# Rotation loop: targets turned a turn ahead, one search for both blocks, decoding behind the second update of M

### What does this kernel compute?

```python
def step(mat, t):
    i, j, theta = t
    c, s = jnp.cos(theta), jnp.sin(theta)
    ri, rj = mat[i], mat[j]
    mat = mat.at[i].set(c * ri - s * rj)
    mat = mat.at[j].set(s * ri + c * rj)
    return (mat, None)
mat, _ = jax.lax.scan(step, jnp.eye(256), (idx_i, idx_j, rots))
x = x + xn @ mat.T + attention(xn)
x = x + experts(layernorm(x))
```

### What was edited?

The turned targets go to PSUM tile `pw` instead of the second half of `pv`, behind level 5, for turn i+2, and their copy `zx` has two buffers. `searched` does the comparisons of both blocks and one reduction over both. `matrices` builds N of both blocks, behind the first update of M. The second update comes next, then the own rows of both blocks, the decoding and the indices. The coefficients of an update are made in one instruction over two PSUM banks.

```diff
-                def zrow(i, b, zx_done=None, vs_done=None):
+                def zrow(i, b):
                     pe.wait_ge(s_par, i + 1)
-                    if zx_done is not None:
-                        pe.wait_ge(s_zx, zx_done)
-                        pe.wait_ge(s_vs, vs_done)
+                    if not (isinstance(i, int) and i == 0):
+                        pe.wait_ge(s_zx, i)
                     for x in X2:
-                        last = pe.transpose(pv[:, D + x * P:D + (x + 1) * P], par[b][:, x, Z:Z + 1].to_broadcast([P, P]), ident[:, :])
+                        last = pe.transpose(pw[:, x * P:(x + 1) * P], par[b][:, x, Z:Z + 1].to_broadcast([P, P]), ident[:, :])
                     last.then_inc(s_zr, 1)
 
...
+                zrow(1, 1)
 
                 def body(i, b):
                     for k in range(LEVELS):
                         for x in X2:
                             level(x, i, b, k)
                         if k == 0:
-                            zrow(i + 1, 1 - b, i + 1, i * 2 + 1)
                             chain_v(0, i, b)
                         if k == 1:
                             chain_d(0, i, b)
                         if k == 3:
-                            pe.wait_ge(s_zx, i + 2)
                             chain_v(1, i, b)
                         if k == 4:
                             chain_d(1, i, b)
+                        if k == 5:
+                            zrow(i + 2, b)
                     for x in X2:
                         n_turned(x, i + 1, 1 - b)
+                    pe.wait_ge(s_zx, i + 3)
...
-                def zrow_kept():
-                    a.activation(zx[:, :, :].rearrange("p a b -> p (a b)"), pv[:, D:2 * D], ACT.Copy).then_inc(s_zx, 1)
+                def zrow_kept(i, b):
+                    a.wait_ge(s_zr, i + 1)
+                    a.activation(zx[b][:, :, :].rearrange("p a b -> p (a b)"), pw[:, 0:D], ACT.Copy).then_inc(s_zx, 1)
 
...
-                a.wait_ge(s_zr, 1)
-                zrow_kept()
+                zrow_kept(0, 0)
                 for x in X2:
                     nt_kept(x, 0)
+                zrow_kept(1, 1)
 
                 def body(i, b):
                     for k in range(LEVELS):
@@ -333,11 +335,11 @@
                             sum_kept(x, i, k)
                         if k == 0:
                             v_kept(0, i, b)
-                            a.wait_ge(s_zr, i + 2)
-                            a.wait_ge(s_setup, i * 2 + 2)
-                            zrow_kept()
                         if k == 3:
                             v_kept(1, i, b)
+                        if k == 5:
+                            a.wait_ge(s_setup, i * 2 + 2)
+                            zrow_kept(i + 2, b)
                     for x in X2:
...
-                def found(x, i, b):
-
-                    base = i * 8 + 4 * x
-                    zrow, p, n = zx[:, x, :], par[b], nxt[b]
-                    for k, q in enumerate((Z, QO, QL)):
-                        last = v.scalar_tensor_tensor(q3[:, k, :], zrow, p[:, x, q:q + 1], zrow, ALU.is_lt, ALU.mult)
+                def searched(i, b):
+                    base = i * 5
+                    p = par[b]
+                    for x in X2:
+                        zrow = zx[b][:, x, :]
+                        for k, q in enumerate((Z, QO, QL)):
+                            last = v.scalar_tensor_tensor(q3[:, x, k, :], zrow, p[:, x, q:q + 1], zrow, ALU.is_lt, ALU.mult)
                     last.then_inc(s_dc, 1)
                     v.wait_ge(s_dc, base + 1)
-                    v.tensor_reduce(pred[x][:, :], q3[:, :, :], AX.X, ALU.max).then_inc(s_dc, 1)
+                    v.tensor_reduce(pred[:, :, :].rearrange("p x k -> p (x k)"), q3[:, :, :, :].rearrange("p x k c -> p (x k) c"), AX.X, ALU.max).then_inc(s_dc, 1)
+
+                def matrices(i, b):
+                    base = i * 5
+                    p, n = par[b], nxt[b]
                     v.wait_ge(s_dc, base + 2)
-                    v.tensor_copy(n[:, x, 2:4], p[:, x, CO:SO + 1])
-                    v.tensor_tensor(n[:, x, 0:2], pred[x][:, 0:2], p[:, x, FS:FO + 1], ALU.max).then_inc(s_dc, 1)
-                    v.wait_ge(s_dc, base + 3)
-                    v.tensor_scalar(n[:, x, 4:5], n[:, x, 0:1], p[:, x, FS:FS + 1], p[:, x, CO:CO + 1], ALU.is_equal, ALU.mult)
-                    v.tensor_scalar(e1[:, :], zrow, n[:, x, 0:1], n[:, x, 2:3], ALU.is_equal, ALU.mult)
-                    v.tensor_scalar(e2[:, :], zrow, n[:, x, 1:2], n[:, x, 3:4], ALU.is_equal, ALU.mult).then_inc(s_dc, 1)
+                    v.tensor_tensor(n[:, :, 0:2], pred[:, :, 0:2], p[:, :, FS:FO + 1], ALU.max).then_inc(s_dc, 1)
+                    v.tensor_copy(n[:, :, 2:4], p[:, :, CO:SO + 1]).then_inc(s_dc, 1)
+                    v.tensor_tensor(lasts[:, :], pred[:, :, 2], p[:, :, Z], ALU.is_equal)
                     v.wait_ge(s_dc, base + 4)
-                    v.tensor_tensor(NN[b][x][:, :], e1[:, :], e2[:, :], ALU.add).then_inc(s_setup, 1)
-                    v.wait_ge(s_setup, i * 2 + (x + 1))
-
-                def rows_of(x, b):
-
+                    v.tensor_tensor(same[:, :], n[:, :, 0], p[:, :, FS], ALU.is_equal)
+                    for x in X2:
+                        v.tensor_scalar(e1[:, x, :], zx[b][:, x, :], n[:, x, 0:1], n[:, x, 2:3], ALU.is_equal, ALU.mult)
+                        last = v.tensor_scalar(e2[:, x, :], zx[b][:, x, :], n[:, x, 1:2], n[:, x, 3:4], ALU.is_equal, ALU.mult)
+                    last.then_inc(s_dc, 1)
+                    v.wait_ge(s_dc, base + 5)
+                    v.tensor_tensor(n[:, :, 4], same[:, :], p[:, :, CO], ALU.mult)
+                    v.tensor_tensor(NB[b][:, :, :], e1[:, :, :], e2[:, :, :], ALU.add).then_inc(s_setup, 2)
+                    v.wait_ge(s_setup, i * 2 + 2)
+
+                def rows_of(b):
                     p = par[b]
-                    v.tensor_scalar(V[b][x][:, D:D + 1], pred[x][:, 2:3], p[:, x, Z:Z + 1], p[:, x, D1:D1 + 1], ALU.is_equal, ALU.mult)
-                    v.tensor_scalar(own[b][x][:, :], rowk[:, :], p[:, x, FS:FS + 1], None, ALU.is_equal).then_inc(s_own, 1)
+                    v.tensor_tensor(VB[b][:, :, D], lasts[:, :], p[:, :, D1], ALU.mult)
+                    for x in X2:
+                        v.tensor_scalar(own[b][x][:, :], rowk[:, :], p[:, x, FS:FS + 1], None, ALU.is_equal).then_inc(s_own, 1)
 
                 def m_update(x, i):
 
                     v.wait_ge(s_dl, i * 2 + (x + 1))
-                    for r in range(2):
-                        last = v.tensor_scalar(kp[:, r:r + 1], pd[r][:, D:D + 1], -1.0, 1.0, ALU.mult, ALU.add)
-                    last.then_inc(s_keep, 1)
+                    v.tensor_scalar(kp[:, :], pdb[:, :, D], -1.0, 1.0, ALU.mult, ALU.add).then_inc(s_keep, 1)
                     v.wait_ge(s_keep, i * 2 + (x + 1))
                     for r in range(2):
                         last = v.scalar_tensor_tensor(M[:, r, :], M[:, r, :], kp[:, r:r + 1], pd[r][:, 0:D], ALU.mult, ALU.add)
@@ -439,23 +448,22 @@
...
-                for x in X2:
-                    found(x, 0, 0)
-                    rows_of(x, 0)
+                searched(0, 0)
+                matrices(0, 0)
+                rows_of(0)
                 decoded(1, 1)
                 indices(2)
 
                 def body(i, b):
                     v.wait_ge(s_zx, i + 2)
                     v.wait_ge(s_R, i * 2 + 1)
-                    found(0, i + 1, 1 - b)
+                    searched(i + 1, 1 - b)
                     m_update(0, i)
-                    rows_of(0, 1 - b)
-                    found(1, i + 1, 1 - b)
+                    matrices(i + 1, 1 - b)
+                    m_update(1, i)
+                    rows_of(1 - b)
                     decoded(i + 2, b)
                     indices(i + 3)
-                    m_update(1, i)
-                    rows_of(1, 1 - b)
```

More of the change, by code:

```diff
@@ L96, in rotation_matrix @@
         nxt = [sb(f"nxt{b}", [P, 2, 5]) for b in X2]
-        zx = sb("zx", [P, 2, P])
-        q3 = sb("q3", [P, 3, P]); pred = [sb(f"pred{x}", [P, 3]) for x in X2]
-        e1 = sb("e1", [P, P]); e2 = sb("e2", [P, P])
+        zx = [sb(f"zx{b}", [P, 2, P]) for b in X2]
+        q3 = sb("q3", [P, 2, 3, P]); pred = sb("pred", [P, 2, 3]); same = sb("same", [P, 2]); lasts = sb("lasts", [P, 2])
+        e1 = sb("e1", [P, 2, P]); e2 = sb("e2", [P, 2, P])
         rowk = sb("rowk", [P, D])
-        NN = [[sb(f"N{b}{x}", [P, P]) for x in X2] for b in X2]
+        NB = [sb(f"N{b}", [P, 2, P]) for b in X2]; NN = [[t[:, x, :] for x in X2] for t in NB]
         NT = [sb(f"NT{x}", [P, P]) for x in X2]
@@ L111, in rotation_matrix @@
         M = sb("M", [P, 2, D]); kp = sb("kp", [P, 2])
-        V = [[sb(f"V{b}{x}", [P, D + 1]) for x in X2] for b in X2]
+        VB = [sb(f"V{b}", [P, 2, D + 1]) for b in X2]; V = [[t[:, x, :] for x in X2] for t in VB]
         pq = [ps(f"pq{x}") for x in X2]
         pst = [ps(f"pss{x}") for x in X2]
```

(12 more changed lines are left out.)

### What does the profiler show before the change?

How to read it: one execution, slowest core, us unless ns; L and a number is a source line. 1 busy time by engine, 2 the same in 40 slices (tenths; PEclk the granted TensorE clock), 3 DMA queues, 4 the chain that set the end, 5 groups by cost and what they waited for, 6 DMA issues and landing times. The chain is left out here.

```text
span 2467.5 us, 41887 instructions
## 1 busy us (share of the span) xinstructions
PE 2016.7 (82%) x13740; PEld 1333.4 (54%) x13740; DVE 1514.1 (61%) x3790; ACT 1113.2 (45%) x2930; POOL 745.3 (30%) x814
## 2 busy tenths in 40 slices
PE   2767888855499998999996899999993059999997
PEld 0222333322388888888885455555552026666665
DVE  5898888861588888888886555555552003444443
ACT  1645666574255555555553455555551022222221
POOL 1101111100466666666663000000001723333231
PEclk9889999988699999999998999999996579999998
DMA  2000000003300000000000111111110242222220
GB/s 85 24 17 26 30 26 28 26 17 129 132 0 0 0 0 0 0 0 0 0 0 13 47 51 51 51 51 57 54 42 24 77 144 75 82 85 82 77 67 7
DMA packets 69318, 103.89 MB, mean 42 GB/s; under 512 B 15560, under 2 KB 58253, under 8 KB 68439
## 3 DMA queue, kind: packets, MB, share of 16 engines
q1 hardware_dynamic: 48531, 71.97, 8.8%
q0 software_dynamic: 20672, 30.38, 4.3%
HBM read 57.48 MB, written 49.98 MB: 44 GB/s over the span
## 5 line engine op out<-in xcount | busy, mean ns | idle before, releaser
L986 ACT ACTIVATE st_F<-st_ps_s 125x512 f32<-125x512 f32 x400 | 206.6, 604 | 125.5 <-PE st_ps_s L924 125.5
L1277 ACT ACTIVATE at_F<-at_ps_s 128x500 f32<-128x500 f32 x400 | 202.9, 599 | 128.1 <-PE at_ps_s L1153 128.1
L1647 PE MATMUL ex_y<-ex_w,ex_hT 128*128 128x256 f32 (+1 forms) x1024 | 227.5, 380 | 0.0
L1637 PE MATMUL ex_h<-ex_XT,ex_w 128*128 128x465 f32 (+1 forms) x512 | 214.0, 579 | 1.7 <-DMA ex_w<-in_w 1.7
L1647 PEld LDWEIGHTS ex_y<-ex_w,ex_hT 128*128 128x128 f32 (+1 forms) x1024 | 187.4, 185 | 32.5 <-issue 3.2
L1723 DVE TENSOR_TENSOR ex_yo<-ex_y,ex_b 128x256 f32<-128x256 f32 x64 | 27.1, 424 | 267.9 <-PE ex_y L1647 267.1
L319 ACT ACTIVATE ST<-pss 128x128 f32<-128x128 f32 (+3 forms) x644 | 168.8, 262 | 16.1 <-PE pss L201 10.3
L201 PE MATMUL pq<-QP 128*128 128x128 f32 (+1 forms) x1104 | 167.0, 274 | 0.0
L1670 ACT ACTIVATE ex_hT<-ex_h,ex_b 128x465 f32<-128x465 f32 (+1 forms) x128 | 85.6, 669 | 178.3 <-PE ex_h L1637 178.3
L1119 POOL TENSOR_TENSOR at_xs<-at_xs,aw_bp 125x512 f32<-125x512 f32 x25 | 31.9, 1277 | 428.1 <-DMA at_xs<-in_x 428.1
L1637 PEld LDWEIGHTS ex_h<-ex_XT,ex_w 128*128 128x128 f32 x512 | 98.3, 192 | 113.6 <-issue 109.6
(11 more groups left out here) (354 smaller groups left out, 4874.8 us busy)
## 6 DMA issues: line engine op xcount, KB each, us to landing
ex_w<-in_w SPq DMA_DIRECT2D x16, 1024.0 KB, 9.6
write_rows<-st_big SPq DMA_DIRECT2D x1, 7812.5 KB
ex_xr<-expert_rows SPq DMA_DIRECT2D x8, 903.0 KB
st_xs<-in_x POOLq DMA_DIRECT2D x50, 125.0 KB, 2.4
xT_tiles<-st_XK POOLq DMA_DIRECT2D x50, 125.0 KB, 2.4
at_xT<-xT_tiles SPq DMA_DIRECT2D x25, 250.0 KB
at_xs<-in_x SPq DMA_DIRECT2D x25, 250.0 KB
x_rows<-x SPq DMA_DIRECT2D x25, 250.0 KB
```

The costliest lines, as they stand in the source:

```text
L986: a.activation(F[g][h][0:T, :], S[h][0:T, :], ACT.Square).then_inc(a_sq, 1)
L1277: a.activation(F[n % 2][h][:, :, :].rearrange("p g t -> p (g t)"), S[h][:, 0:2 * TW], ACT.Square).then_inc(a_sq, 1)
L1637: last = pe.matmul(p_h[n % 2][:, 0:hi - lo], w1s[:, b, k, f * P:(f + 1) * P], XT[b][:, k, lo:hi], start=(k == 0), stop=(k == KC - 1))
L1647: last = pe.matmul(p_y[n % 2][0:m, 0:C], hT[:, f, j * P:j * P + m], w2s[:, b, f, :], start=(f == 0), stop=(f == FC - 1))
```

### What were the times without the change?

| | |
|---|---|
| median of 3 runs | 2474.99 us (2468.92 to 2485.89) |
| profiled execution, its own time | 2469.22 us |
| its span | 2467.5 us |
| rotation loop, first and last instruction of L192 | 662.5 and 1328.8 us |
| turns of the loop (L183: two a turn, x92) | 46 |
| stretch 1000 to 1200 us: TensorE / VectorE / ScalarE / GpSimd busy | 181.93 / 167.66 / 115.49 / 124.75 us |
| its granted TensorE clock | 1.00 |

### What was expected?

The prediction took the rotation loop to be bound by a ring between TensorE and VectorE. Per turn, 3.0 - 0.3 - 1.37 = +1.3 us, over 46 turns +61 us, gave about 2536 us, range 2500 to 2562.

### Did it help?

Slower: a run takes 2.7% more time than it did.

The changed kernel takes 2545.25 us (median of 4 runs, 2544.29 to 2546.45) against 2477.34 us for the kernel before (2468.92 to 2485.89). The ratio is 1.0274, 95% interval 1.0237 to 1.0311: slower by 2.7%. The profiled execution has a span of 2542.2 us against 2467.5 us, 74.7 us more. One later launch of the kernel before took 2625.5 us at a granted clock of 0.814 and is outside every ratio given here.

A forecast was written before the change was run, and what follows sets the result against it.

The forecast's parts named there:

- old stops for M removed: TensorE's stops before the two products with M, in the rotation loop: claimed to vanish, saving 1.37 us a turn.
- new stop, net: TensorE waits behind level 5 for decoded targets: 3.0 us a turn, less 0.3 because level 6 no longer awaits ScalarE.
- The chain on VectorE: From the second M product's end: update 1.1, own rows 0.34 each, decoding 1.54, flag and handovers 0.35; 3.7 us in all.
- the flag and the handovers: Estimated 0.35 us on VectorE, counted with update, own rows and decoding before the targets come.
- VectorE gets fewer instructions, worth nothing by itself: In the rotation loop VectorE would have slack, so its fewer instructions were claimed to gain nothing by themselves.
- The way to the other side: Decoding done when TensorE reaches the turned targets, leaving only the 63 us gain: 2412 us; faster by over 1%: 0.06.

### Why was the prediction right, and what was wrong in its sum?

**The main cause.** In the changed kernel TensorE turns the targets of turn i+2 behind level 5 of turn i, but VectorE decodes them only behind the second update of M, whose operand TensorE made in level 4 of the same turn. TensorE stops 2.17 us in each of 46 turns, and its granted clock falls from 1.00 to 0.91 in the mean of the loop. With the decoding alone moved ahead of the second update, the kernel took 2383.15 us instead of 2545.25 us, TensorE did not stop, and the clock was 1.00. The direction, the engine, the wait and its place were predicted, and the time, 2536 us forecast in a range of 2500 to 2562 us, came out at 2545.25 us. That it came out inside the range is in part luck, as the sum shows.

**The sum.** Measured turns: 12.98 us with no stop (decoding ahead of the second update), 14.79 us before, 15.22 us in the changed kernel with nine transposes that nobody reads put into the stop, which leave 1.18 us of it and a clock of 1.00, 16.52 us in the changed kernel. From these:

| term, us a turn | predicted | measured | from |
|---|---|---|---|
| old stops for M removed | -1.37 | -1.81 | 14.79 - 12.98 |
| new stop, net | +3.0 - 0.3 | +2.24 | 15.22 - 12.98 |
| lower clock | not in the sum | +1.30 | 16.52 - 15.22 |
| sum | +1.3 | +1.73 | 16.52 - 14.79 |

So the new stop was put 0.46 us too high and the old ones 0.44 us too low, which both made the forecast too slow, and the missing term of 1.30 us more than made up for them. That was luck: without the clock, the stop costs only 0.43 us a turn more than the change saves, 20 us in 46 turns. The kernel with the transposes in its stop indeed took 2490.3 us against 2468.08 us for the kernel before, below the range of 2500 to 2562 us. Three quarters of the loss, 1.30 of 1.73 us, is the clock. Over the 45 turns between the first and the last, 1.73 us a turn make the 77.5 us by which the loop is longer; the profiled spans differ by 74.7 us and the medians by 67.9 us.

**The new stop was put at 3.0 us and measured 2.17 us.** The chain on VectorE, from the end of the second product for M to the decoded parameters, was counted at 3.7 us and took 2.9 us (1026.01 to 1028.91 us); TensorE came back 0.1 us later. The update took the 1.1 us that was counted. The 0.35 us for the flag and the handovers, an estimate, hardly appear: each operation starts within 0.1 us of the end of the one in front of it. Decoding took 1.29 us (1027.62 to 1028.91), not 1.54 us, since its third instruction took 0.22 us and not 0.47 us as in the kernel before; why, no run shows. Two own rows take 0.61 us back to back, not twice 0.34 us. TensorE was through level 5 0.9 us behind the product for M, not 0.7 us.

**The old stops were put at 1.37 us and are worth 1.81 us.** The prediction took the idle time that the profile shows in front of the products with M. TensorE without any stop needs 12.98 us a turn, 0.44 us less than that would give. Taken from start to start (707 to 1247 us), the last products ahead of the two stops hold 0.88 and 0.76 us a turn more than the same products in the kernel with the decoding ahead, and the products with M that start behind each stop 0.17 us, 1.81 us together. Products overlap when they follow one another (pairs start 0.22 us apart and show 0.39 us), and a stop takes this overlap away too, beside its idle time.

**The clock was not in the sum.** The kernel before stopped twice in a turn and ran at 1.00, and the prediction has no term for a clock that changes. The changed kernel shows 0.91. The products behind the stop took 356 to 396 ns, against 273 to 287 ns with the decoding ahead and no stop, and products of 128 columns started 0.21 us apart there instead of 0.11 us (pairs 0.43 instead of 0.22 us), at half the rate: 1.2 instead of 2.4 GHz. The Trainium skill, "TensorE: Matmul & The Clock Gate", Part 1, states that these two levels are the only ones of this gate; the trace agrees by that factor of two. An estimate by that page: a mean of 0.91 is then 18% of the time at the lower level, 3.0 of 16.5 us, of which half is lost at most; the runs say 1.30 us. The same page, under "HAM oscillation — how this bites in real kernels", describes a kernel that waits in every tile of its loop and starts each next tile at the low level. The trace agrees in kind: in every stretch of the loop the clock was 0.91 with the stop and 1.00 with nine transposes in it. It differs in one thing: here the first products behind a stop could still run at the higher level. In the turn at 1029 us the granted clock was 1.00 during the stop and for the first microsecond behind it, and 0.50 from 1031 to 1034 us.

**"VectorE gets fewer instructions, worth nothing by itself"** held for the changed kernel, where VectorE waited 5.3 us a turn for TensorE. It does not hold once TensorE's stop is gone: with the decoding ahead, the kernel took 2383.15 us with the merged search and 2413.64 us with search and N made block by block as in the kernel before (0.9657 and 0.9759 of the kernel before, timed beside each).

**The way to the other side** (decoding done when TensorE asks, 2412 us) did not occur. Once it was made so, the kernel took 2383.15 us.

**Left open.** Four transposes in the stop leave 1.73 us of it, and turning the targets behind level 6 and the turned matrices makes two stops of 1.17 and 0.66 us close together; both kernels stayed at 0.91. Why these bring the clock down and the one of 1.18 us with nine transposes does not, was not settled.

### What carries over to other kernels?

When work is made a turn ahead, check where its own input is made: here the consumer moved to level 5 of this turn and the producer to behind the update that waits for level 4 of this turn, so the slack of a whole turn became a stop. Put the producer ahead of the wait with which it has nothing to do; here that was one line, worth 162 us. When a change gives TensorE a new stop in every turn, price the clock too: here it cost more than the stop's excess over the old ones.

### What did the runs show of the hardware?

Stops of TensorE in one turn, and the granted clock in the loop:

| kernel | stops, us | clock |
|---|---|---|
| decoding ahead of the second update | none | 1.00 |
| the same, search and N block by block | 0.63 | 1.00 |
| before | 0.59 and 1.10 in the turn at 1008 us, about 6 us of products between them (1.37 in a mean turn) | 1.00 |
| nine transposes in the stop | 1.18 | 1.00 |
| targets turned behind level 6 and the turned matrices | 1.17 and 0.66, the targets' transposes between them | 0.91 |
| four transposes in the stop | 1.73 | 0.91 |
| changed | 2.17 | 0.91 |

Between four and nine transposes in the stop, 0.55 us of idle time in a turn of about 16 us decided over 53 us of the kernel's time (2543.39 against 2490.3 us).

The fall also came late, and the trace shows it directly. The changed kernel around one stop, which lasts from 1026.87 to 1029.04 us (stretch, its length, busy us of PE, PEld, DVE, ACT, POOL with instructions; then granted clock, DMA share, GB/s):

```profile
1027.00:1029.00 2.00, 0.00 (x0) 0.00 (x0) 1.87 (x13) 0.16 (x1) 0.00 (x0) 1.00 0.00 0
1029.00:1030.00 1.00, 0.96 (x8) 0.84 (x8) 0.95 (x4) 0.50 (x3) 0.00 (x0) 1.00 0.00 0
1030.00:1031.00 1.00, 1.00 (x8) 0.91 (x7) 0.93 (x6) 0.50 (x3) 0.00 (x0) 0.81 0.00 0
1031.00:1034.00 3.00, 3.00 (x15) 2.99 (x15) 2.23 (x6) 1.25 (x4) 2.16 (x2) 0.50 0.02 1
1034.00:1035.00 1.00, 1.00 (x7) 0.86 (x6) 0.00 (x0) 0.54 (x3) 0.96 (x2) 0.99 0.06 2
```

The clock is 1.00 throughout the stop and for the first microsecond behind it. It is at half from 1031 to 1034 us, when TensorE is busy all the time, and then back. The mean of 0.91 in a turn is made of these two levels. The timeline of the changed kernel behind one stop (start us, duration us, engine, line, operation):

```profile
1029.73 0.39 PE L213 MATMUL pq<-ident,N 128*128 128x128 f32 x2
1030.12 1.60 PE L279 MATMUL pw<-ST,R 128*128 128x128 f32 x8
...
1031.95 0.63 PE L201 MATMUL pq<-NT,N 128*128 128x128 f32 x2
1032.37 0.64 PE L201 MATMUL pq<-N,NT 128*128 128x128 f32 x2
```

The same in the kernel with decoding ahead:

```profile
1001.11 0.39 PE L213 MATMUL pq<-ident,N 128*128 128x128 f32 x2
1001.38 1.13 PE L279 MATMUL pw<-ST,R 128*128 128x128 f32 x8
...
1002.56 0.39 PE L201 MATMUL pq<-NT,N 128*128 128x128 f32 x2
1002.78 0.39 PE L201 MATMUL pq<-N,NT 128*128 128x128 f32 x2
```

The turned matrices (L213), 0.7 us behind the end of this stop, still take 0.39 us. The products for WT (the turned W that the next turn applies to M, L279) take 1.60 instead of 1.13 us, and level 0 starts its pairs 0.42 us apart instead of 0.22 us. So the cost of the stop lies on products that did not wait for anything, and a view of waits alone does not show it.
